# Reordering POOL's memsets, folding clamps into maxima, and grouping value products in a two-layer attention kernel

**Trace summary.** The page is one execution under the profiler, slowest core; times in us unless marked ns, Lnnn a source line. Parts: engine busy times, 40 slices in busy tenths (PEclk is TensorE's granted clock), DMA queues, the critical chain, the costliest instruction groups (busy, mean ns, idle before and its releaser), DMA issues.

```text
span 224.6 us, 3916 instructions; the slowest of 8 cores (221.9 to 224.6 us)
## 1 busy us (share of the span) xinstructions
PE 209.2 (93%) x1530; PEld 166.7 (74%) x1530; DVE 123.9 (55%) x222; ACT 135.1 (60%) x260; POOL 74.7 (33%) x82
## 2 busy tenths in 40 slices
PE   8298979899999999999999997998899999999994
PEld 7295968678788788888878955987566666576694
DVE  3708866887676475642234477469565775750031
ACT  8025646587787785769857836765455635436532
POOL 5710046985224324214543732579500000000010
PEclk9859999999999999999999999999699999999999
DMA  2999920000000000000000000000000000000000
GB/s 49 306 350 309 301 107 3 0 1 3 3 0 0 0 0 3 0 0 0 3 1 0 3 0 0 3 1 0 0 0 3 3 0 3 0 1 3 0 3 12
DMA packets 3458, 8.28 MB, mean 37 GB/s; under 512 B 784, under 2 KB 1408, under 8 KB 3440
## 3 DMA queue, kind: packets, MB, share of 16 engines
q1 hardware_dynamic: 3440, 8.03, 11.3%
HBM read 7.97 MB, written 0.07 MB: 36 GB/s over the span
## 4 chain that ended last, share of the span: by engine, by line
PE 81%; DVE 12%; DMA 1%; issue 1%; ACT 1%; POOL 1%; SPq 0%; DVEq 0%; POOLq 0%
PE ps L608 9%; PE ps L513 7%; PE ps L601 6%; PE ps L666 6%; PE ps L598 4%; PE ps L646 4%; PE ps L599 4%; PE ps L648 4%; PE ps L647 4%; DVE pmax L532 4%; PE ps L341 3%; PE ps L287 2%; PE ps L1092 2%; PE ps L1093 2%; DVE norm L302 2%; PE ps L567 2%
## 5 line engine op out<-in xcount | busy, mean ns | idle before, releaser
L618 ACT ACTIVATE pT<-ps 125x448 f32<-125x448 f32 x80 | 43.3, 545 | 30.0 <-PE ps L608 28.2
L539 DVE TENSOR_REDUCE pmax<-ps 112x1 f32<-112x500 f32 (+1 forms) x66 | 43.5, 677 | 25.1 <-PE ps L513 24.9
L626 POOL TENSOR_TENSOR p_lo<-pT,p_hi 125x448 fp32r<-125x448 f32 x20 | 23.8, 1189 | 41.3 <-ACT p_hi L622 41.2
L312 POOL TENSOR_TENSOR rstd<-var,neg_half 128x1 f32<-128x1 f32 x6 | 3.4, 559 | 80.9 <-DVE var L296 80.9
L622 ACT CAST p_hi<-pT 125x448 fp32r<-125x448 f32 x48 | 27.3, 568 | 1.4
L513 PE MATMUL ps<-c_hi,q_hi 99*112 99x500 f32 (+1 forms) x66 | 26.3, 411 | 0.7
L626 DVE TENSOR_TENSOR p_lo<-pT,p_hi 125x448 fp32r<-125x448 f32 x28 | 18.2, 650 | 12.4 <-ACT p_hi L622 12.0
L601 PE MATMUL ps<-qk_hi,k_hl 128*125 128x448 f32 x48 | 20.3, 426 | 0.0
L608 PE MATMUL ps<-q_lo,c_hi 99*125 99x448 f32 x48 | 18.4, 382 | 0.1
L598 PE MATMUL ps<-q_lo,c_hi 96*125 96x448 f32 x48 | 18.2, 380 | 0.0
L646 PE MATMUL ps<-p_hi,cv_hi 125*97 125x448 f32 x48 | 17.7, 369 | 0.1
(11 more groups left out here) (195 smaller groups left out, 415.4 us busy)
## 6 DMA issues: line engine op xcount, KB each, us to landing
ctxa<-in_ctx SPq DMA_DIRECT2D x2, 594.0 KB, 10.6
full<-in_full SPq DMA_DIRECT2D x1, 631.0 KB, 14.0
sa_wq<-in_sa_wq SPq DMA_DIRECT2D x1, 512.0 KB, 6.0
sa_wk<-in_sa_wk SPq DMA_DIRECT2D x1, 512.0 KB, 7.6
sa_wv<-in_sa_wv SPq DMA_DIRECT2D x1, 512.0 KB, 8.7
sa_wo<-in_sa_wo SPq DMA_DIRECT2D x1, 512.0 KB, 10.3
ca_wq<-in_ca_wq SPq DMA_DIRECT2D x1, 512.0 KB, 12.5
ca_wo<-in_ca_wo SPq DMA_DIRECT2D x1, 512.0 KB, 15.8
```

The costliest lines, as they stand in the source:

```text
L539: dve.tensor_reduce(pmax[0:w, u % B, t, i % NB:i % NB + 1], ps[0:w, g % 2, 0:BLK], AX.X, ALU.max).then_inc(sem(n + ".free"), 1)
L618: act.activation(pT[g % (DEPTH, PAIR_DEPTH)[layer]][:, :], ps[0:KP, 2 + g % 3, 0:HS], ACT.Exp, scale=scale).then_inc(sem(n + ".p"), 1)
L626: eng.tensor_tensor(p_lo[g % DEPTH][:, :], pT[g % DEPTH][:, :], p_hi[g % DEPTH][:, :].bitcast(F32), ALU.subtract).then_inc(sem("ca0" + sig ...
```

**Timings so far.**

| what | value |
| --- | --- |
| time, median of 3 runs | 227.37 us (226.53 to 228.47) |
| the profiled execution: time / span | 226.4 us / 224.6 us |
| PE, DVE, ACT, POOL busy | 93%, 55%, 60%, 33% |
| share of the chain that ended last: PE, DVE | 81%, 12% |
| sa_wq, sa_wk, sa_wv: issued at / median from issue to landing | 2.09 / 6.0, 2.56 / 7.6, 3.04 / 8.7 us |
| granted TensorE clock, 0 to 8, 8 to 10, 10 to 14, 14 to 16, 16 to 18 us | 1.00, 0.78, 0.50, 0.51, 1.00 |
| 20 records of idle products from 0.98 us | 4.64 us |

**Task.**

```python
h = layernorm(x); q, k, v = h @ wq, h @ wk, h @ wv
x = x + softmax(mask(q @ k.T * scale)) @ v @ wo + b      # self attention, 56 x 56 for each head
h = layernorm(x); q = h @ wq2; k, v = ctx @ wk2, ctx @ wv2
x = x + softmax(mask(q @ k.T * scale)) @ v @ wo2 + b2    # cross attention, 56 x 1500 for each head
x = x + ff(layernorm(x))                                 # 128 -> 512 -> 128
```

**Modification.** POOL waits for the first norm's output before it clears the later constants. A spare column of `pmax` holds -2^99, so that layer 1's reduction takes in the clamp; self attention's clamp is folded into the instruction that adds the negated maximum. Layer 1's value products of two pairs (four chunks) are issued one after the other at every fourth chunk. PE's idle products ahead of and behind the first norm's transpose are gone.

```diff
-START_CLOCK, LN_CLOCK, PAIR_CLOCK = 10, 8, 2
+LN_CLOCK, PAIR_CLOCK = 8, 2
...
-        pmax, nmax = sb("pmax", [128, B, BATCH_TILES, NB]), sb("nmax", [128, B, BATCH_TILES])
+        pmax, nmax = sb("pmax", [128, B, BATCH_TILES, NB + 1]), sb("nmax", [128, B, BATCH_TILES])
...
             dve.tensor_reduce(m, src, AX.X, ALU.max, negate=True).then_inc(sem(n + ".hmax"), 1)
-            steps = 2 if masked else 1
+            dve.wait_ge(*upto(n + ".hmax", j + 1))
+            shift = m.unsqueeze(2).broadcast_to([128, 8, S])
             if masked:
-                dve.wait_ge(*upto(n + ".hmax", 2 * j + 1))
-                dve.tensor_scalar(m, m, FLOOR, None, ALU.min).then_inc(sem(n + ".hmax"), 1)
-            dve.wait_ge(*upto(n + ".hmax", steps * (j + 1)))
-            dve.tensor_tensor(of_heads(probs, j), src, m.unsqueeze(2).broadcast_to([128, 8, S]), ALU.add
-                              ).then_inc(sem(n + ".shift"), 1)
+                ins = dve.scalar_tensor_tensor(of_heads(probs, j), shift, FLOOR, src, ALU.min, ALU.add)
+            else:
+                ins = dve.tensor_tensor(of_heads(probs, j), src, shift, ALU.add)
+            ins.then_inc(sem(n + ".shift"), 1)
...
-            dve.tensor_reduce(m, pmax[0:w, u % B, first:end, :], AX.X, ALU.max, negate=True).then_inc(sem(n + ".neg"), 1)
-            if layer == 1:
-                dve.wait_ge(*upto(n + ".neg", 2 * u + 1))
-                dve.tensor_scalar(m, m, FLOOR, None, ALU.min).then_inc(sem(n + ".neg"), 1)
+            if layer == 1 and u == 0:
+                dve.wait_ge(*upto("floors", 1))
+            dve.tensor_reduce(m, pmax[0:w, u % B, first:end, 0:NB + layer], AX.X, ALU.max, negate=True
+                              ).then_inc(sem(n + ".neg"), 1)
...
-                if layer == 1 and g >= PAIR_LAG and (g - PAIR_LAG) % 2 == 1:
+                if layer == 1 and (g - PAIR_LAG) % 4 == 3 and g >= 4:
+                    value_pair_pe(pe, g - PAIR_LAG - 2)
                     value_pair_pe(pe, g - PAIR_LAG)
...
+                value_pair_pe(pe, NC * UNITS - 3)
                 value_pair_pe(pe, NC * UNITS - 1)
...
             pool.memset(v_bd1[:, :, :, :, :], 0.0).then_inc(sem("v1_zero"), 1)
+            pool.memset(pmax[:, :, :, NB:NB + 1], -FLOOR).then_inc(sem("floors"), 1)
             pool.memset(o_sb[:, :, :, :], 1.0).then_inc(sem("o_ones"), 1)
...
             ln_pool(pool, "ln0")
+            pool.wait_ge(*upto("ln0.norm", 1))
             constants_pool(pool, True)
...
-            pe.wait_ge(*upto("idle", 1))
-            keep_clock_pe(pe, 6, START_CLOCK)
             pe.wait_ge(*upto("ident_in", 16))
             ln_pe(pe, "ln0")
-            keep_clock_pe(pe, 6, 2)
             pe.wait_ge(*upto("ln0.hT", 1))
+            pe.wait_ge(*upto("idle", 1))
             qk0_pe(pe)
```

More of the change, by code:

```diff
@@ L531, in first_maxima_dve @@
                 dve.wait_ge(*upto(n + ".piece", 2 * k + 2))
-                dve.tensor_reduce(pmax[0:w, 0, :, :].rearrange("p t k -> p (t k)")[:, 2 * k:2 * k + 2],
+                at, end = (i + i // NB for i in (2 * k, 2 * k + 1))
+                dve.tensor_reduce(pmax[0:w, 0, :, :].rearrange("p t k -> p (t k)")[:, at:end + 1:end - at],
                                   ps[0:w, bank:bank + 2, 0:BLK], AX.X, ALU.max).then_inc(sem(n + ".free"), 2)
@@ L562, in shift_pe @@
             n, g = f"ca{layer}", pieces(layer, u) + maxima(layer, u)
-            pe.wait_ge(*upto(n + ".neg", (1 + layer) * (u + 1)))
+            pe.wait_ge(*upto(n + ".neg", u + 1))
             pe.wait_ge(*upto(n + ".free", g - 1))
```

**Estimate beforehand.** PE was taken to bound the kernel, with three places hanging on DVE or on the order of PE's products. The terms 2.9 + 2.9 + 2.4 summed to 8.2 us less; the forecast was 219.5 us, range 216.5 to 223.

**Effect.** Faster: a run takes 4.4% less time than it did.

The changed kernel takes 217.41 us as the median of 4 runs (217.05 to 217.72), beside 227.38 us for the kernel before in the same job (226.53 to 228.47): a ratio of 0.956, 95% interval 0.952 to 0.960, so 10.0 us less. The profiled execution took 217.72 us with a span of 215.9 us.

The account below looks back on a forecast made before the run.

Parts of the forecast that it names:

- All three gains: First layer's products starting earlier, 2.9 us; layer 1's clamps gone from the chain, 2.9 us; value products grouped, 2.4 us.
- one term that was set to nothing: At the start, removal of PE's idle products: given no gain, at most 0.5 us lost.
- The norm, forecast 2.9 us: At the start: with POOL's memsets behind the norm, first layer's products start near 8.1 instead of 11.04 us.
- the 0.41 us that it took for the same form with POOL idle: First norm: the same form was said to take 0.41 us with POOL idle, against 3.58 us beside the memsets.
- That hT's scaling, which reads PSUM, would not be held: At the start: memsets now run beside hT's scaling; a norm that reads PSUM took 0.40 us beside POOL.
- I give their removal nothing, at most 0.5 us lost: Idle products around the first norm's transpose: they ran at 232 ns a record, as at low clock, so removal gains nothing.
- The clamps, forecast 2.9 us: Layer 1's chain: two clamps of 0.90 and 1.78 us beside POOL, with their waits and the small ones, 2.9 us less.
- The grouping, forecast 2.4 us: Layer 1's value products: twelve changes of shape at 0.3 us go, 3.6 us, counted as 2.4 for longer DVE waits.
- the deduction: Grouping: 3.6 us counted as only 2.4, as four chunks in a row wait more for DVE's 0.68 us reductions.

**Why the prediction was right, and where it missed.**

The direction and the size were forecast well: 219.5 us expected with a range of 216.5 to 223, and 217.41 measured. (Its sum of 8.2 us gives 219.2; it does not account for the last 0.3.) All three gains were sized too small, and one term that was set to nothing cost most of a microsecond, so it is partly luck that the sum comes so near the mean core's 8.0 us.

The main cause of the gain is that three DVE instructions, the first norm and two clamps, no longer stand until POOL's instructions end. Letting POOL's memsets run beside the first norm again made the changed kernel 3.28 us slower (220.69 instead of 217.41), and giving layer 1 its clamp instructions back made it 3.63 us slower (221.04): together 6.9 us, of which about 1 us is a fall of PE's clock that the clamps set off. Grouping the value products gave another 2.96 us (220.37 without it), and leaving out the idle products cost 0.89 (216.52 with them). 3.28 + 3.63 + 2.96 - 0.89 is 8.98 us, beside the 9.33 that the whole change brought when it was measured again (226.74 to 217.41). The rest has a likely place: the cross attention of layer 1 took 52.60 us on six cores of the kernel before and 52.22 with the clamps folded and single pairs, but with the pairs grouped 49.59 (on the cores whose clock stayed up) and 49.57, so the clamps cost 0.4 us there only while the pairs stood alone.

- **The norm, forecast 2.9 us: the mechanism was right, and 3.28 measured.** The norm's 3.58 us had ended with POOL's memsets; free of them it took 0.35 us and the first products started at 7.97 us as a mean, instead of 11.25. One reading under it was wrong: the 0.41 us that it took for the same form with POOL idle belongs to the later norms, which read PSUM and had a POOL instruction beside them. No row of before showed this norm free. That hT's scaling, which reads PSUM, would not be held was right too: 0.41 us beside a memset. On two cores of the kernel with the memsets put back the norm got in behind the first memset and took 1.83 us, which shows that it waits for an instruction's end and does not slow down.
- **"I give their removal nothing, at most 0.5 us lost": the step that failed.** With the idle products put back the kernel took 0.89 us less. The step was argued from the idle products themselves, which ran at 232 ns a record, the low clock's pace, and from the granted clock of 0.50 that followed on the slowest core. But that core was not typical. Before, the 32 records of q and k products took 4.55 to 5.19 us on seven cores and 5.96 on that one; after, 5.28 to 6.67. The q products alone took 2.83 to 3.64 us before and 3.56 to 3.78 after. The idle products brought the full clock nearer: with them put back they reached 275 ns themselves on five of six cores, but on three of these the clock fell again behind them. The Trainium skill, TensorE: Matmul & The Clock Gate, What's actually happening, has it that "the default state is throttled, and activity releases the throttle"; the trace agrees, with 421 ns a record at first and 275 later.
- **The clamps, forecast 2.9 us: 3.63 measured, the term was too small.** What stands on the chain was, if anything, overcounted: 0.99 us in the self attention and 1.80 ahead of the cross attention, of which 0.25 came back as a wait for ACT's copies, 2.5 in all. What the sum left out is what a stall of PE sets off. With the clamps back, PE idled 1.6 us for one, and on five of eight cores the granted clock then fell to 0.50 and cost the cross attention 1.0 to 2.4 us more. The slowest of eight cores sets the time, so the clamps cost 3.6 us. The kernel before had the same idle time on all eight cores and the fall on two, one of them the slowest: the 6 among its clock slices.
- **The grouping, forecast 2.4 us: 2.96 measured; the 0.3 us a change of shape was right, the count and the deduction were off.** The forecast was twelve changes of shape between wide and narrow products at 0.3 us, less 1.2 us for longer waits on DVE's maxima. It is 11 changes, 24 groups of value products against 13. With one chunk's products put between the two pairs again the cross attention grew by 3.33 us over them, 0.3 each; with single pairs it grew by 2.65. Those two kernels have equally many changes, but in the first DVE's maxima hold 6.6 us of the chain, as in the whole change, and in the second 3.5; so the 0.68 us between them is most likely what the longer waits cost, and the deduction was of the right kind and nearly twice too large. The other 0.3 us of the 2.96 lies outside the cross attention; the first layer's q and k products took 0.2 us longer in the profiled execution with single pairs (6.05 beside 5.85 us as a mean), which grouping does not touch.
- **Why 10.0 and not 8.0.** The mean core gained 8.0 us. The slowest core of before had been at the low clock in two places, which the prediction read as its ordinary pace, and the slowest span fell by 8.7; the rest is that the median of before lay 1.0 us above its profiled execution and that of after 0.3 below.

**What to carry to other kernels.**

A DVE instruction that reads and writes SBUF and takes several times its free duration, ending with a POOL instruction, is held by it: move POOL's work behind it, or fold the instruction into one that reads PSUM or reduces. Here the form that reads PSUM kept its 0.62 us and a reduction in SBUF its 0.17 us beside POOL, where a clamp of four columns took 1.75. A stall of PE costs more than its length where the clock falls after it, and with eight cores the worst one counts, so look for low clock on every core and not on the slowest alone. Where PE alternates between full-width products and narrow ones side by side, count the alternations and group them as far as the buffers allow.

**What was not expected of the hardware.**

- The granted clock read 1.00 in every window of 2 us up to 18 us after the change, while the first q products took 421 ns a record, against 275 ns at the full clock. Before the first change of level is recorded, the records' durations tell the level, not the clock row.
- With the clamps put back the clock fell on five cores of eight behind a PE idle time of 1.62 to 1.66 us, and on core 0 it read 0.50 from 156 to 162 us with PE busy throughout, on the other four for about half as long; on three cores it did not fall. In the kernel before the same idle time had it fall on two of eight. The same instructions with the same gaps gave both.
- With the memsets beside the norm again, the same norm took 3.62 us on six cores and 1.83 us on two: between POOL instructions in a row a held DVE instruction sometimes gets in.
